# Scan stage of a gated cross-attention stack: z's norm on GpSimd, products reordered, fillers, and a second, turned output product in attention

## What was changed

GpSimd norms z, as (x - mean) * scale, ahead of its wait for B and C. VectorE's product of du and B for groups 0 and 1 moves from between the step products to behind them. VectorE, not ScalarE, copies the second half's state sums. GpSimd makes the C product of group 6 too, from an own copy of C. TensorE's spreading of C is reordered, and fillers go in between. In attention the centred x is transposed early; the output product is also made with features on partitions, and VectorE adds the two straight into `xnt`. The ordinary product is still made, for the statistics and the residual.

```diff
-        BY_DVE, RING = 2, 3
+        BY_DVE, RING, C_BY_POOL = 2, 3, 7
+        c_last = experts_room[:, 1024:1024 + 2 * T].rearrange("p (n l) -> p n l", n=2)
+        x_bt = y_gated[:, :].rearrange("p (e l) -> p e l", e=HALVES)
...
 # GpSimd
             angles()
+            pool.wait_ge(ld_rows, 16)
+            pool.wait_ge(zscale_ready, 1)
+            for e in range(HALVES):
+                ch.then(pool.tensor_scalar(z_normal[:, e, :], x_rows[:, e, 0:T], z_mv[:, e, 0:1], z_scale[:, e:e + 1],
+                                           ALU.subtract, ALU.mult), z_normed)
             pool.wait_ge(bc_copied, 1)
...
-            for g in range(GROUPS - BY_DVE):
+            for g in range(C_BY_POOL):
...
+                of = c_last if g == 6 else c_wide[g // 2][:, g % 2 * 2:g % 2 * 2 + 2, :]
...
 # ScalarE
             widen_b(2)
-            states_turn(0)
+            act.wait_ge(s0_rows, 1)
+            ch.then(act.activation(s0_t[:, 0, :], S0_BANKS[0][:, 0:P], ACT.Copy), s0_copied)
             act.wait_ge(first_zero, 1)
             act.wait_ge(delta_ready, 1)
-            decays(0)
-            states_turn(1)
-            for g in range(1, GROUPS):
+            for g in range(GROUPS):
                 decays(g)
                 if g in (1, 2, 4):
                     widen_c(g // 2)
+                if g == 5:
+                    act.wait_ge(dbu_by_pool, 6)
+                    ch.then(act.activation(c_last, DVE_BANK[:, 0:2 * T].rearrange("p (n l) -> p n l", n=2), ACT.Copy), c_copied)
...
-            turned_copy("m1")
             norm_rstd("m1")
...
 # VectorE
             softplus(1, delta, delta_ready)
-            ch.then(dve.tensor_scalar(z_bias[:, :], z_shift[:, :], -1.0, None, ALU.mult))
-            ch.behind()
-            for e in range(HALVES):
-                ch.then(dve.tensor_scalar(z_normal[:, e, :], x_rows[:, e, 0:T], z_scale[:, e:e + 1], z_bias[:, e:e + 1],
-                                          ALU.mult, ALU.add), z_normed)
...
             for i in range(4):
                 step_products(i)
-            first_inputs()
...
             for i in range(6, 8):
                 step_products(i)
-            ch.behind()
+            first_inputs()
+            dve.wait_ge(s0_rows, 2)
+            ch.then(dve.tensor_copy(s0_t[:, 1, :], S0_BANKS[1][:, 0:P]), s0_copied)
+            ch.behind(1)
             for e in range(HALVES):
                 carried(0, e)
...
+                if half:
+                    dve.wait_ge(x_b_turned, 1)
+                    ch.then(dve.tensor_copy(x_bt[:, :, :], XB_BANK[:, 0:HALVES * T].rearrange("p (e l) -> p e l", e=HALVES)))
...
+            for e in range(HALVES):
+                dve.wait_ge(zt_ready, e + 1)
+                ch.then(dve.scalar_tensor_tensor(xnt[:, e, :], ZT_BANKS[e][:, 0:T], gate[:, 1:2], x_bt[:, e, :], ALU.mult, ALU.add),
+                        norm["m1"]["xnt_copied"])
             dve.wait_ge(o_ready, 1)
...
 # TensorE
-            keep_warm(4, bank[4])
+            keep_warm(2, bank[4])
             pe.wait_ge(dtx_copied, 1)
...
             spread(WIDE_BANK, 0, 4, b_ready)
+            keep_warm(2, bank[2])
             pe.wait_ge(delta_ready, 1)
             spread(DVE_BANK, 0, 0, b_ready)
             exponents(1, range(0, 2))
+            keep_warm(2, bank[2])
             pe.wait_ge(b_copied, 1)
             spread(WIDE_BANK, 0, 8, b_ready)
             exponents(1, range(2, 4))
+            keep_warm(3, bank[2])
             pe.wait_ge(b_copied, 2)
             spread(WIDE_BANK, 0, 12, b_ready)
             state_rows(0)
             state_turn(0)
+            pe.wait_ge(factor_ready, 8)
+            keep_warm(3, bank[6])
+            pe.wait_ge(b_copied, 3)
+            spread(WIDE_BANK, NS, 0, c_ready)
+            state_rows(1)
             pe.wait_ge(dbu_by_dve, 1)
             spread(DVE_BANK, NS, NS - 2 * BY_DVE, c_ready)
-            pe.wait_ge(factor_ready, 8)
-            keep_warm(2, bank[6])
-            state_rows(1)
-            pe.wait_ge(b_copied, 3)
-            spread(WIDE_BANK, NS, 0, c_ready)
             state_turn(1)
+            keep_warm(5, bank[4])
...
-                    if k == "m1" and c == 0:
-                        pe.wait_ge(m1_mean_ready, 1)
...
+            def rows_b_turned():
+                pe.wait_ge(x_b_ready, 1)
+                for e in range(HALVES):
+                    last = pe.transpose(XB_BANK[:, e * T:(e + 1) * T], x_at_b[:, e * P:(e + 1) * P], ident_f[:, :])
+                last.then_inc(x_b_turned, 1)
+
+            def out_product_turned(half):
                 pe.wait_ge(attn_copied, half + 1)
                 pe.wait_ge(wout_centred, 1)
+                for e in range(HALVES):
+                    last = pe.matmul(ZT_BANKS[e][:, 0:T], w_out[:, half, e * P:(e + 1) * P], attn_t[:, half, :], start=(half == 0),
+                                     stop=(half == 1), skip_group_check=True)
+                    if half:
+                        last.then_inc(zt_ready, 1)
...
+            rows_b_turned()
             values(SETS - 1)
             rows_turned(2)
             attn_turn(0)
             rows_turned(3)
+            out_product_turned(0)
+            attn_turn(1)
             out_product(0)
-            keep_warm(1, bank[2])
-            attn_turn(1)
-            keep_warm(1, bank[2])
+            out_product_turned(1)
             out_product(1)
-            keep_warm(3, bank[2])
-
-            turn("m1")
             experts("m1")
```

More of the change, by code:

```diff
@@ L178, in program @@
         z_scale = sb("z_scale", [P, HALVES])
-        z_bias, z_neg, z_shift = (sb(n, [P, HALVES]) for n in ("z_bias", "z_neg", "z_shift"))
+        z_neg, z_shift = (sb(n, [P, HALVES]) for n in ("z_neg", "z_shift"))
         z_normal = sb("z_normal", [P, HALVES, T])
@@ L262, in program @@
                              "hc_by_dve", "hc_by_pool", "hc_used"))
-        norm = {k: {n: sem(f"{n}_{k}") for n in ("stats_ready", "rstd_ready", "xn_ready", "xnt_ready", "xnt_copied")}
-                for k in xs}
+        norm = {k: {n: sem(f"{n}_{k}") for n in ("stats_ready", "rstd_ready", "xnt_copied") + more}
+                for k, more in (("m0", ("xn_ready", "xnt_ready")), ("at", ("xnt_ready",)), ("m1", ()))}
         moe = {k: {n: sem(f"{n}_{k}") for n in (
@@ L277, in program @@
                              "o_copied", "o_turned", "attn_ready", "attn_turned", "attn_copied", "o_ready", "stored"))
-        x_done, x_at_ready, bias_ready, q_mean_ready, wq_centred, wout_centred, m1_mean_ready = (
-            sem(n) for n in ("x_done", "x_at_ready", "bias_ready", "q_mean_ready", "wq_centred", "wout_centred", "m1_mean_ready"))
+        x_done, x_at_ready, bias_ready, q_mean_ready, wq_centred, wout_centred, x_b_ready, x_b_turned, zt_ready = (
+            sem(n) for n in ("x_done", "x_at_ready", "bias_ready", "q_mean_ready", "wq_centred", "wout_centred", "x_b_ready", "x_b_turned", "zt_ready"))
         block = ctx.enter_context(nc.Block())
@@ L289, in program @@
         S1_BANKS, S2_BANKS, MT_BANK, O_BANKS = bank[0:3], (bank[4], bank[5], bank[6]), bank[7], (bank[3], bank[3], bank[7], bank[1])
-        MT_BANKS_DVE, OT_BANKS, AT_BANKS, Z_BANK = (bank[7], bank[1], bank[2]), (bank[5], bank[6]), (bank[0], bank[4]), bank[3]
+        MT_BANKS_DVE, OT_BANKS, AT_BANKS, Z_BANK, ZT_BANKS, XB_BANK = (bank[7], bank[1], bank[2]), (bank[5], bank[6]), (bank[0], bank[4]), bank[0], (bank[5], bank[7]), bank[2]
         K_BANK, V_BANK, Q_MEAN_BANK = bank[6], bank[2], bank[0]
@@ L460, in _ @@
                     pool.wait_ge(hc_used, g - 3)
+                of = c_last if g == 6 else c_wide[g // 2][:, g % 2 * 2:g % 2 * 2 + 2, :]
                 ch.then(pool.tensor_tensor(
-                    hc[:, g % 4, :, :, :], states[:, g % 4, :, :, :],
-                    c_wide[g // 2][:, g % 2 * 2:g % 2 * 2 + 2, :].unsqueeze(2).broadcast_to([P, 2, HALVES, T]), ALU.mult), hc_by_pool)
+                    hc[:, g % 4, :, :, :], states[:, g % 4, :, :, :], of.unsqueeze(2).broadcast_to([P, 2, HALVES, T]), ALU.mult),
+                    hc_by_pool)
             ch.then(pool.memset(v_ones[:, :, :, :], 0.0))
@@ L581, in widen_c @@
             def widen_c(i):
-                act.wait_ge(c_ready, i + 2)
+                act.wait_ge(c_ready, i + 2 if i else 1)
                 if i:
@@ L585, in widen_c @@
                 ch.then(act.activation(c_wide[i], WIDE_BANK[:, :].rearrange("p (n l) -> p n l", n=4), ACT.Copy), c_copied)
-            def states_turn(e):
-                act.wait_ge(s0_rows, e + 1)
-                ch.then(act.activation(s0_t[:, e, :], S0_BANKS[e][:, 0:P], ACT.Copy), s0_copied)
             act.wait_ge(a_ready, 1)
@@ L813, in group_outputs @@
             def group_outputs(g):
-                dve.wait_ge(c_ready, 1)
+                dve.wait_ge(c_ready, 2)
                 dve.wait_ge(scan_done, g + 1)
@@ L845, in _ @@
                 group_states(g)
-                if g >= GROUPS - BY_DVE:
+                if g >= C_BY_POOL:
```

(25 more changed lines are left out.)

## What the kernel has to compute

```python
x = x + tanh(g_xattn[0]) * ssm(ctx, layernorm(x), ...)      # the scan stage
x = x + tanh(g_ffn[0]) * moe0(layernorm(x))                 # 8 experts and a shared one
x = x + tanh(g_xattn[1]) * attention(layernorm(x), ctx)     # 32 heads of 8, then @ Wout + bout
x = x + tanh(g_ffn[1]) * moe1(layernorm(x))                 # 8 experts

def ssm(hidden, z, ...):
    u = silu(conv(in_proj @ hidden) + conv_b)
    dt_lo, B, C = split(x_proj @ u)                          # 8, 16, 16 rows
    delta = softplus(dt_proj @ dt_lo + dt_proj_b)
    state = state * exp(delta_t * A) + (delta_t * u_t) * B_t # over t, 16 states a channel
    y_t = sum over the 16 states of state * C_t
    return (y + D * u) * silu(z)
```

## Where the time went without the edit

| | before |
|---|---|
| median of 3 runs | 118.64 us (118.13 to 118.77) |
| time of the profiled execution | 118.06 us |
| its slowest core, first to last instruction | 116.3 us |
| spans of the 8 cores | 113.2 to 116.3 us |
| mean granted TensorE clock of the cores | 0.941 to 0.984 |
| busy, slowest core: PE, DVE, ACT, POOL | 104.5, 70.0, 71.2, 43.9 us |
| first scan starts, slowest core | 28.14 us |
| last sum of the scan stage ends (PE, L1150) | 42.53 us |
| first expert matmul of the last stage | 97.89 us |

### Profiler output for the unedited kernel

How to read it: one execution, slowest core, us unless ns; L and a number is a source line. 1 busy time by engine, 2 the same in 40 slices (tenths; PEclk the granted TensorE clock), 3 DMA queues, 4 the chain that set the end, 5 groups by cost and what they waited for, 6 DMA issues and landing times.

```text
span 116.3 us, 2211 instructions; the slowest of 8 cores (113.2 to 116.3 us)
## 1 busy us (share of the span) xinstructions
PE 104.5 (90%) x785; PEld 71.6 (62%) x790; DVE 70.0 (60%) x176; ACT 71.2 (61%) x158; POOL 43.9 (38%) x82
## 2 busy tenths in 40 slices
PE   5999988677599997999999999889899999999990
PEld 2468432554499974566677975446676655567880
DVE  0195999963898833789355106669979535742101
ACT  4557979256988016859785953189999824533210
POOL 8997469992898942000000000746630000000000
PEclk9999999559656999999999999999999999999999
DMA  2989999999999994000434400000000000000001
GB/s 70 190 270 328 279 275 353 301 309 309 311 327 332 309 327 186 20 0 0 135 90 113 175 34 0 3 0 6 0 0 6 0 6 0 3 0 0 0 3 45
DMA packets 5547, 14.86 MB, mean 128 GB/s; under 512 B 720, under 2 KB 2384, under 8 KB 5464
## 3 DMA queue, kind: packets, MB, share of 16 engines
q1 hardware_dynamic: 5536, 14.72, 41.1%
HBM read 14.20 MB, written 0.52 MB: 127 GB/s over the span
## 4 chain that ended last, share of the span: by engine, by line
PE 70%; DVE 14%; ACT 7%; issue 3%; DMA 3%; POOL 1%; DVEq 0%; POOLq 0%
PE bank L1197 21%; PE bank L1219 11%; PE bank L1150 9%; PE bank L1030 3%; PE bank L1102 3%; PE bank L1303 3%; DMA firsts<-in_first 3%; PE bank L1208 3%; PE bank L1264 2%; DVE room L787 2%; PE bank L1046 2%; PE bank L1293 2%; ACT room L676 2%; PE bank L1254 2%; ACT room L682 2%
## 5 line engine op out<-in xcount | busy, mean ns | idle before, releaser
L1197 PE MATMUL bank<-w_gu,xnt 128*128 128x384 f32 (+4 forms) x80 | 25.4, 463 | 0.0
L1197 PEld LDWEIGHTS bank<-w_gu,xnt 128*128 128x128 f32 x80 | 14.6, 190 | 8.2 <-issue 1.2
L940 DVE SCALAR_TENSOR_TENSOR experts_room<-experts_room,weight,bank 128x176 f32<-128x176 f32 (+9 forms) x25 | 7.7, 357 | 12.9 <-ACT experts_room L634 12.9
L1030 PE MATMUL bank<-warm 128*128 128x512 bf16 x43 | 13.1, 423 | 1.7 <-DVE mean_of L730 1.2
L1219 PE MATMUL bank<-w_down,experts_room 128*128 128x256 f32 (+1 forms) x56 | 13.6, 382 | 0.0
L1150 PE MATMUL bank<-ident_f,room 128*128 128x128 f32 x64 | 10.9, 338 | 1.3 <-POOL room L461 1.3
L634 ACT ACTIVATE experts_room<-bank,rstd_m 128x384 f32<-128x384 f32 (+2 forms) x10 | 5.6, 556 | 10.5 <-PE bank L1197 10.5
L340 POOL TENSOR_TENSOR room<-room,q_tables 128x128 f32<-128x128 f32 x2 | 0.8, 430 | 28.5 <-ACT room L671 28.5
L972 DVE TENSOR_REDUCE mx<-bank 128x2 f32<-128x512 f32 x16 | 9.9, 683 | 2.6 <-PE bank L1264 2.6
L1150 PEld LDWEIGHTS bank<-ident_f,room 128*128 128x128 f32 x64 | 10.4, 250 | 1.6 <-POOL room L461 1.5
L1219 PEld LDWEIGHTS bank<-w_down,experts_room 128*128 128x128 f32 (+1 forms) x56 | 9.9, 190 | 1.3 <-issue 0.3
(11 more groups left out here) (211 smaller groups left out, 185.8 us busy)
## 6 DMA issues: line engine op xcount, KB each, us to landing
w_gu<-in_gu SPq DMA_DIRECT2D x6, 768.0 KB, 14.7
w_down<-in_down SPq DMA_DIRECT2D x8, 384.0 KB, 15.2
k_stack<-scratch SPq DMA_DIRECT2D x9, 128.0 KB
w_gu<-in_gu SPq DMA_DIRECT2D x1, 777.0 KB, 9.7
w_gu<-in_gu SPq DMA_DIRECT2D x1, 776.0 KB, 14.7
kvs<-in_kv SPq DMA_DIRECT2D x1, 514.0 KB, 6.4
w_down<-in_down SPq DMA_DIRECT2D x2, 256.0 KB, 19.4
w_gu<-in_gu SPq DMA_DIRECT2D x1, 512.0 KB, 15.7
```

The source lines that it names most:

```text
L940: ch.then(dve.scalar_tensor_tensor(h[:, c % 2, at:to], silu[:, c % 2, at:to], cw[:, w:w + 1], U_BANKS[c % 2][:, at:to], ALU.mult, ALU.mult ...
L1030: pe.matmul(spare[:, 0:FILL], warm[:, 0:P], warm[:, 0:FILL], start=True, stop=True)
L1197: last = pe.matmul(banks[c % 2][:, 0:cols.stop - cols.start], xnt[:, e, :], w[:, e, cols], start=(e == 0), stop=(e == 1))
```

## A guess before measuring

The prediction took a chain through VectorE and TensorE to hold the profiled core in the scan stage. With 3.0 us off there and 0.6 in attention, 118.6 less 3.6 gave 115.0 us, between 113.3 and 117.2.

## Measured

Faster: a run takes 4.1% less time than it did.

| | before | after |
|---|---|---|
| median | 118.5 us (118.13 to 118.77) | 113.89 us (113.14 to 116.96) |
| ratio | | 0.959, 95% interval 0.953 to 0.965 |
| time of the profiled execution | 118.06 us | 113.14 us |
| its slowest core (core 0 in both) | 116.3 us | 111.4 us |
| spans of the 8 cores | 113.2 to 116.3 us | 110.7 to 111.4 us |

The time fell by 4.6 us.

What follows compares the result with a forecast made beforehand.

Steps and rivals of the forecast that it cites:

- The positions: Scan stage: first scan near 26 us, GpSimd's output products from about 27.3 until about 37, sums end near 39.
- z's norm: Scan stage: its 2.11 us on VectorE precede the step products; on GpSimd, these start about 2.1 us sooner.
- The first scan: About 2.2 us sooner, near 26: norm and B's product off the path, less one VectorE copy and eight fillers.
- The clock: TensorE's sums end near 39 instead of 42.5 us: 3.5 us if the fillers hold the clock, 3.0 with part lost.
- The feared cost of the fillers: Ahead of the second state: clock falls, eight fillers cost 0.43 us each instead of 0.22; time 119.5 us; slower 0.06.
- The second state: Ahead of the second half's state: B's product leaves the path; VectorE's added copy takes back part, no separate size.
- The seventh output product on GpSimd: Behind the first scan: seven products instead of six, 1.26 us each, 8.8 us from about 27.3, until about 37.
- Attention: At its end, turned product and addition replace three fillers (0.65 us) and the turning (0.37): 0.6 us off, nothing taken back.

## Review

### Why the prediction was right in its time and wrong in its reasons

The largest single cause of the measured 4.6 us is TensorE's clock in the scan stage, which the added fillers (matmuls on zeros) hold: it is about half of the gain. With the new fillers alone, the kernel before went from 118.6 to 115.6 us, a ratio of 0.981 or 2.3 us, and the granted clock of its cores, 0.941 to 0.984 before, became 1.000. With the fillers taken out, the changed kernel went from 113.9 to 116.0, and its clock fell to 0.939 to 0.985. So they are worth 2.1 to 3.0 us. All else without them has the same ratio of 0.981. Of that other half the traces show 1.2 us in the scan stage of the profiled core (from the end of `delta` to the gate's product 23.4 us with the fillers alone and 22.2 in the changed kernel) and 0.6 us at the end of attention.

Two stretches are used below: from the end of `delta`, VectorE's step width, to the first scan, and from there to the start of the gate's product on VectorE, which follows the last sum over the states.

- **The time.** The prediction gave 115.0 us, 113.3 to 117.2; measured 113.89. It said faster, and took 3.0 us off in the scan stage and 0.6 in attention. On the profiled core the scan stage gave 4.0 (42.55 to 38.53 us).
- **The positions.** It put the first scan near 26 us, GpSimd's seven output products (the products with C) from 27.3 to about 37, and the end of the sums near 39. They came at 25.97, 27.34 to 36.07, and 38.51.
- **z's norm: the step that failed.** The prediction took the 2.11 us of z's norm out of VectorE's path and let the first scan come sooner by it, and took VectorE's product of du and B off the path beside it. With the fillers in place, either move is enough. From `delta` to the first scan it took 10.5 us with both on VectorE's path, 9.5 with only the norm put back, 9.1 to 9.6 with only the product put back, and 9.1 to 9.6 with neither. With the norm put back the kernel took 114.02 us against 113.89. The fillers keep TensorE busy until 21.3 us in the changed kernel, and only then does it start the first state sums, though the four step products that they wait for had started at 16.60 and take 2.5 us in all. On GpSimd the norm is not free either: on five of eight cores that engine came late to `du_pre`, and `delta` took 1.0 us instead of 0.42. With the fillers as before, the same move is worth 1.6 us (117.6 against 116.0), but part of this is clock, which with the norm on VectorE fell ahead of the first scan on all eight cores instead of three. The terms could not be added: each was sized against the kernel before, and they use the same room.
- **The first scan: right by luck.** It came 2.17 us sooner where 2.2 were forecast, but of other parts. On the profiled core the fillers alone shortened the stretch from `delta` by 1.1 us (11.5 to 10.5), because the two state sums then took 1.11 us each instead of 1.97 and 1.70. The two moves on VectorE together gave 0.9 (10.5 to 9.6), and `delta` ended 0.2 us sooner. The prediction had the fillers there as a cost only.
- **The clock: a term too small.** It counted 3.5 us with the clock held, cut to 3.0 for part of it lost. Nothing was lost: 0.998 or more on all cores of the profiled execution. A group's sums took 0.89 to 1.16 us at full clock. The 5.42 us for four groups before are a mix: at half clock until 36.9 us, at full clock behind. That half clock follows a TensorE that waits is seen in the changed kernel without its added fillers: TensorE was busy for 0.15 of 2 us, and the granted clock was 0.61 in the next 2 us and 0.50 in those after. The Trainium skill, "TensorE: Matmul & The Clock Gate", section "What's actually happening", says that the throttled state is the default and activity releases it. The traces agree: 1.000 on every core of the kernel before with the fillers, 0.941 to 0.984 without.
- **The feared cost of the fillers was real, but small at full clock.** Without them, on cores where the clock held, the first stretch took 8.0 us; with them it took 9.1 on cores where `delta` was as short. So they cost 1.1 us on the way to the first scan, and they are worth it because the stretch behind then takes 12.6 us and not 14.1 to 15.2.
- **The second state.** The carried state of the second half of the channels comes from sums that VectorE copies in the changed kernel and ScalarE copied before. VectorE's copy was counted as a cost on the path. Undone, together with the place of the product of du and B, the kernel took 114.49 us, 0.6 more. The first scan came no sooner for it. What it frees is ScalarE, which then has the decays of two groups ready, and the 13.0 us from the first scan to the gate's product become 12.6.
- **The seventh output product on GpSimd** was placed rightly and brought nothing that shows: 13.0 us from the first scan to the gate's product with it and the old path to the second state, 12.9 without it.
- **Attention: the right sum of two terms.** 0.6 us was forecast, and by the traces 0.62 was got: 0.93 at the first expert matmul, less 0.31. The prediction said that nothing downstream would take its gain back, so the agreement is luck in part. The chain of the changed kernel there runs on from the ordinary product through the addition for `xn`, the statistics, the scale and ScalarE's table load, which starts 1.90 us behind the first expert matmul (94.59 against 92.69) where it started 0.41 behind it before (98.30 against 97.89). The turned product let TensorE start early, but not the norm.

What stays open is which of the fillers hold the clock, and whether fewer would. Open too is what z's norm on VectorE would cost without the fillers if the clock held, since no run separates the two.

### What to carry to other kernels

Before adding up gains that reach one engine's queue, ask which of them fill the same gap: two pieces taken out of the same engine's work ahead of the same matmuls can be worth no more than one (9.5 and 9.6 us to the first scan with either of them out, 9.6 with both, 10.5 with none), and fillers take room there too. Look at the clock's slices first when TensorE waits between bursts: fillers that cost 1.1 us ahead of the first scan gave 2.1 to 3.0 us in all here. If an engine copies something in the middle of work that it could do ahead, hand the copy to one that is waiting anyway.

### What the runs showed of the hardware

Vector work and GpSimd work got in each other's way more than the prediction allowed for. GpSimd's norm of z took 1.78 us for two 128x128 tiles (1.59 or more on every core) while VectorE worked beside it, and two `tensor_scalar` of the same shape (`diag_d`, at 7.94 us in the kernel before) took 0.72. That VectorE's work made the difference is not shown: the norm also reads a second scalar from a tile, and no run has it in a quiet stretch. The gap was too short for it, and B and C reached GpSimd's rounding 1.1 us late (13.15 us, with the data there at 12.01). In turn `du_pre` slid against VectorE's subtraction for `delta`. Timeline of core 0, after:

```profile
15.35 1.01 DVE L770 TENSOR_TENSOR delta<-room 128x256 f32<-128x256 f32 x1
15.36 0.71 POOL L448 TENSOR_TENSOR du_pre<-delta_pre,u 128x256 f32<-128x256 f32 x1
```

The subtraction took 1.01 us, and 0.42 on cores 3, 4 and 5, where `du_pre` was already over. The subtraction for `xn` took 0.35 us in the changed kernel, and with z's norm back on VectorE, where GpSimd's memset had started first:

```profile
39.15 0.95 POOL L477 MEMSET room<- 128x1024 bf16 x1
39.33 0.91 DVE L953 TENSOR_SCALAR xn<-x_m,m_sum 128x256 f32<-128x256 f32 x1
```

That is 0.56 us more, the larger part of what that kernel loses. The Trainium skill, "SBUF — State Buffer", section "Who interferes with whom", says that the two engines share a pair of SBUF ports under an exclusive lock. The first trace agrees: 1.01 us is 0.42 and most of the 0.71 us of `du_pre`, though VectorE's record starts 0.01 us ahead of GpSimd's.
